# The mix of a pair of heads behind the scores of the next pair, four query tiles, and a last step with an order of its own

### What is the reference?

```python
q = (xq @ Wq.T).reshape(B, SQ, NUM_HEADS, HEAD_DIM)
kv = (xkv @ Wkv.T).reshape(B, SKV, 2, NUM_HEADS, HEAD_DIM)
k, v = (kv[:, :, 0], kv[:, :, 1])
att = jax.nn.softmax(jnp.einsum('bxhd,byhd->bhxy', q, k) * scale, axis=-1)
x = jnp.einsum('bhxy,byhd->bxhd', att, v).reshape(B, SQ, H)
...
x = x + _L0_xattn_ref(_layernorm(x, axis=-1), ctx_1024, L0_xattn_Wq, L0_xattn_Wkv, L0_xattn_Wout, L0_xattn_bout)
x = x + _L0_attn_ref(_layernorm(x, axis=-1), L0_attn_W_m, L0_attn_v_vec, L0_attn_W_proj, L0_attn_out_scale)
x = x + _L0_ffn_ref(_layernorm(x, axis=-1), L0_ffn_Wr, L0_ffn_W1, L0_ffn_W2)
```

### What was edited?

In every step the mix of pair gp-1 stands behind the scores of pair gp in TensorE's list, where the mix of pair gp stood at the end of its own period. ScalarE reads the mix of the pair before after the first exponential, no longer at the head of the period. The query tiles are four, and GpSimd fills them up to three pairs ahead. The 33rd step (pairs 124 to 127, from LATE on) leaves the lists: the transposes go into the three `proj` banks, which the projections no longer use, the scores of the next pair follow chunk by chunk behind the transposes of this one, and each engine has a written order.

```diff
+QRING = 4
+LATE = ALL_PAIRS - PERIODS
...
-PE_STEPS = [("scores", 0), ("turn", 0), ("keys", 0), ("probs", 0), ("turn", 1), ("keys", 1), ("probs", 1), ("probs", 2), ("turn", 2),
-            ("values", 0), ("probs", 3), ("turn", 3), ("values", 1), ("mix", 0)]
-ACT_STEPS = [("products", 0), ("turn", 0), ("exp", 0), ("exp", 1), ("exp", 2), ("keys", 0), ("turn", 1), ("exp", 3), ("high", 0),
+PE_STEPS = [("scores", 0), ("mix", 0), ("turn", 0), ("keys", 0), ("probs", 0), ("turn", 1), ("keys", 1), ("probs", 1), ("probs", 2), ("turn", 2),
+            ("values", 0), ("probs", 3), ("turn", 3), ("values", 1)]
+ACT_STEPS = [("turn", 0), ("exp", 0), ("products", 0), ("exp", 1), ("exp", 2), ("keys", 0), ("turn", 1), ("exp", 3), ("high", 0),
...
-        qb_hi = sb("qb_hi", [P, 2, P], F32R)
-        qb_lo = sb("qb_lo", [P, 2, P], F32R)
+        qb_hi = sb("qb_hi", [P, QRING, P], F32R)
+        qb_lo = sb("qb_lo", [P, QRING, P], F32R)
...
+        def probs_bank(gp, u):
+
+            return s_ps[:, u, :] if gp < LATE else proj[((gp - LATE) * SBANKS + u) % BANKS][:, :]
...
-            queries(0)
+            for gp in range(QRING - 1):
+                queries(gp)
             for gp in range(ALL_PAIRS):
-                if gp + 1 < ALL_PAIRS:
-                    queries(gp + 1)
+                if gp:
+                    pool.wait_ge(o_done, gp)
+                if gp + QRING - 1 < ALL_PAIRS:
+                    queries(gp + QRING - 1)
...
             def turn_probs(gp, u):
 
                 pe.wait_ge(exp_done, gp * SBANKS + u + 1)
+                if gp >= LATE:
+                    n = (gp - LATE) * SBANKS + u
+                    if n < BANKS:
+                        pe.wait_ge(low_done, len(USES))
+                    else:
+                        pe.wait_ge(e_lo_done, LATE * SBANKS + n - BANKS + 1)
...
-                        elif what == "mix" and gp >= 0:
-                            mix(gp)
+                        elif what == "mix" and gp >= 1:
+                            mix(gp - 1)
+            scores(LATE)
+            mix(LATE - 1)
+            for gp in range(LATE, ALL_PAIRS):
+                for u in range(SBANKS):
+                    turn_probs(gp, u)
+                    if gp + 1 < ALL_PAIRS:
+                        if u == 0:
+                            pe.wait_ge(qb_done, 8 * gp + 16)
+                        score(gp + 1, u)
+                mix(gp)
...
+            for gp in range(LATE, ALL_PAIRS):
+                exp(gp, 0)
+                exp(gp, 1)
+                products(gp - 1)
+                high(gp, 0)
+                exp(gp, 2)
+                high(gp, 1)
+                exp(gp, 3)
+                high(gp, 2)
+                high(gp, 3)
             products(ALL_PAIRS - 1)
...
+            for j in range(SBANKS):
+                maxima(LATE, j)
+            for gp in range(LATE, ALL_PAIRS):
+                for u in range(SBANKS):
+                    low(gp, u)
+                    if gp + 1 < ALL_PAIRS:
+                        maxima(gp + 1, u)
+            denominators(B - 1)
```

More of the change, by code:

```diff
@@ L363, in queries @@
             def queries(gp):
-                n, k, at = gp // PERIODS, gp % PERIODS, gp % 2
-                if gp >= 2:
-                    pool.wait_ge(o_done, gp - 1)
+                n, k, at = gp // PERIODS, gp % PERIODS, gp % QRING
                 pool.wait_ge(q_in[n % 2], 64 * (n // 2) + 64)
-                if gp >= 2:
-                    pool.wait_ge(s_done, (gp - 1) * SBANKS)
+                if gp >= QRING:
+                    pool.wait_ge(s_done, (gp - QRING + 1) * SBANKS)
                 for r in range(4):
@@ L394, in _ @@
                 p = gp % PAIRS
-                pool.wait_ge(qb_done, 8 * min(gp + 2, ALL_PAIRS))
+                pool.wait_ge(qb_done, 8 * min(gp + QRING, ALL_PAIRS))
                 pool.wait_ge(av_read, gp + 1)
@@ L445, in values, with score @@
                 mm.then_inc(filled, 1)
+            def score(gp, j):
+                n = width(j)
+                k = k2[:, KEY_SLOTS[gp // PERIODS, gp % PERIODS, j], 0:n]
+                pe.matmul(s_ps[:, j, 0:n], qb_hi[:, gp % QRING, :], k, start=True, stop=False)
+                pe.matmul(s_ps[:, j, 0:n], qb_lo[:, gp % QRING, :], k, start=False, stop=True).then_inc(s_done, 1)
             def scores(gp):
@@ L455, in scores @@
                         pe.wait_ge(e_lo_done, (gp - 1) * SBANKS + j + 1)
[L456 to L459, removed]
+                    score(gp, j)
             def turn_probs(gp, u):
                 pe.wait_ge(exp_done, gp * SBANKS + u + 1)
+                if gp >= LATE:
[4 more added lines that the diff above has]
+                        pe.wait_ge(e_lo_done, LATE * SBANKS + n - BANKS + 1)
                 for k, i in enumerate(CHUNKS[u]):
                     n = TOKENS[i]
-                    mm = pe.transpose(s_ps[0:n, u, k * P:(k + 1) * P], e[:, i * P:i * P + n], ident[:, :])
+                    mm = pe.transpose(probs_bank(gp, u)[0:n, k * P:(k + 1) * P], e[:, i * P:i * P + n], ident[:, :])
                 mm.then_inc(et_done, 1)
@@ L487, in _ @@
                 turn(n)
-            for s in range(STEPS):
+            for s in range(2 * B):
                 for i in range(PERIODS):
@@ L493, in _ @@
                             turn(turns[k])
-                        elif what == "keys" and s < 2 * B:
+                        elif what == "keys":
                             keys(s, i, k)
-                        elif what == "values" and s < 2 * B:
+                        elif what == "values":
                             values(s, i, k)
@@ L539, in prob_parts, with probs_out @@
             return whole + [(k, 1) for k, t in enumerate(tiles) if TOKENS[t] < P]
-        def probs_out(u, k, n):
+        def probs_out(gp, u, k, n):
             tok = TOKENS[CHUNKS[u][k]]
-            return s_ps[0:tok, u, k * P:(k + n) * P].rearrange("t (i x) -> t i x", x=SQ)
+            return probs_bank(gp, u)[0:tok, k * P:(k + n) * P].rearrange("t (i x) -> t i x", x=SQ)
         def probs_to(u, k, n, part):
@@ L587, in high @@
                 for k, n in prob_parts(u):
-                    ins = act.activation(probs_to(u, k, n, 0), probs_out(u, k, n), ACT.Copy)
+                    ins = act.activation(probs_to(u, k, n, 0), probs_out(gp, u, k, n), ACT.Copy)
                 ins.then_inc(e_hi_done, 1)
@@ L639, in low @@
                 for k, n in prob_parts(u):
-                    ins = dve.tensor_tensor(probs_to(u, k, n, 1), probs_out(u, k, n), probs_to(u, k, n, 0).bitcast(F32), ALU.subtract)
+                    ins = dve.tensor_tensor(probs_to(u, k, n, 1), probs_out(gp, u, k, n), probs_to(u, k, n, 0).bitcast(F32), ALU.subtract)
                 ins.then_inc(e_lo_done, 1)
```

### What does the profiler show before the change?

How to read it: one execution, slowest core, us unless ns; L and a number is a source line. 1 busy time by engine, 2 the same in 40 slices (tenths; PEclk the granted TensorE clock), 3 DMA queues, 4 the chain that set the end, 5 groups by cost and what they waited for, 6 DMA issues and landing times. The chain is left out here.

```text
span 2397.3 us, 41341 instructions
## 1 busy us (share of the span) xinstructions
PE 2257.1 (94%) x16124; PEld 2178.9 (91%) x16124; DVE 1313.0 (55%) x2655; ACT 1197.6 (50%) x3158; POOL 545.2 (23%) x1417
## 2 busy tenths in 40 slices
PE   7999999999999999999999999999999584599995
PEld 6999999999999999999999999999999353599995
DVE  5566666666666666666666666666665378200002
ACT  2465656566555656565656565665565330111110
POOL 1022222222222222222222222222222256100001
PEclk9999999999999999999999999999999897799998
DMA  5111111111011111111111111110100430477673
GB/s 211 43 41 27 43 30 36 31 35 38 28 38 32 44 28 41 30 43 27 41 30 41 30 36 31 35 38 28 38 19 4 141 124 0 140 251 255 242 260 100
DMA packets 96913, 163.49 MB, mean 68 GB/s; under 512 B 14912, under 2 KB 25664, under 8 KB 96592
## 3 DMA queue, kind: packets, MB, share of 16 engines
q1 hardware_dynamic: 90576, 149.83, 19.7%
q0 software_dynamic: 6144, 11.02, 2.0%
HBM read 145.02 MB, written 15.79 MB: 67 GB/s over the span
## 5 line engine op out<-in xcount | busy, mean ns | idle before, releaser
L423 PE MATMUL proj<-wkv_hi,cT_hi 128*128 128x256 f32 (+1 forms) x1664 | 490.4, 295 | 0.0
L621 DVE TENSOR_TENSOR k<-proj,k 64x384 fp32r<-64x384 f32 (+1 forms) x512 | 293.2, 573 | 347.8 <-ACT k L558 344.3
L425 PE MATMUL proj<-wkv_hi,cT_lo 128*128 128x256 f32 (+1 forms) x1664 | 469.9, 282 | 0.0
L424 PE MATMUL proj<-wkv_lo,cT_hi 128*128 128x256 f32 (+1 forms) x1664 | 469.6, 282 | 0.0
L423 PE MATMUL proj<-cT_hi,wkv_hi 128*128 128x384 f32 (+1 forms) x1024 | 370.2, 361 | 0.7 <-DVE cT_lo L616 0.6
L425 PE MATMUL proj<-cT_hi,wkv_lo 128*128 128x384 f32 (+1 forms) x1024 | 352.9, 345 | 0.0
L424 PE MATMUL proj<-cT_lo,wkv_hi 128*128 128x384 f32 (+1 forms) x1024 | 351.9, 344 | 0.0
L571 ACT ACTIVATE e<-s_ps,neg_max 128x384 f32<-128x384 f32 (+1 forms) x512 | 299.2, 591 | 87.4 <-DVE neg_max L635 78.4
L399 POOL TENSOR_TENSOR o<-av 128x64 f32<-128x64 f32 x128 | 40.9, 319 | 1314.4 <-PE s_ps L459 1268.6
L632 DVE TENSOR_REDUCE mx<-s_ps 128x1 f32<-128x384 f32 (+1 forms) x512 | 258.1, 566 | 108.8 <-PE s_ps L459 107.2
L423 PEld LDWEIGHTS proj<-wkv_hi,cT_hi 128*128 128x128 f32 (+1 forms) x1664 | 311.1, 187 | 0.7 <-DVE cT_lo L616 0.6
(11 more groups left out here) (176 smaller groups left out, 3456.5 us busy)
## 6 DMA issues: line engine op xcount, KB each, us to landing
w<-in_L_ffn_W_dram SPq DMA_DIRECT2D x64, 1024.0 KB, 7.7
ring<-in_ctx_dram SPq DMA_DIRECT2D x192, 256.0 KB
q<-q_dram POOLq DMA_DIRECT2D x128, 32.0 KB, 3.1
o_dram<-o SPq DMA_DIRECT2D x64, 64.0 KB, 1.7
ob<-o_dram SPq DMA_DIRECT2D x16, 256.0 KB, 3.7
disp<-zeros SPq DMA_DIRECT2D x1, 2560.0 KB, 16.3
xin<-disp SPq DMA_DIRECT2D x8, 320.0 KB, 7.3
eout<-y POOLq DMA_DIRECT2D x8, 320.0 KB, 3.1
```

The lines of the kernel that those rows point to most:

```text
L423: pe.matmul(out, w_hi, m_hi, start=first, stop=False)
L424: pe.matmul(out, w_hi, m_lo, start=False, stop=False)
L425: return pe.matmul(out, w_lo, m_hi, start=False, stop=last)
L621: ins = dve.tensor_tensor(keys_to(s, i, k, sub, 1), keys_out(s, i, k, sub), keys_to(s, i, k, sub, 0).bitcast(F32), ALU.subtract)
```

### How fast was the old version?

| | |
|---|---|
| time, median of 3 runs | 2398.99 us (2398.8 to 2399.89) |
| the profiled execution: time | 2399.02 us |
| the profiled execution: span | 2397.3 us |
| TensorE busy | 2257.1 us (94%) |
| VectorE busy | 1313.0 us (55%) |
| ScalarE busy | 1197.6 us (50%) |
| GpSimd busy | 545.2 us (23%) |
| TensorE busy, from 1860 to 1870 us of the span | 7.56 us of 10 |

### What happened to the run time?

The kernel needs nearly the same time, 0.26% less.

The changed kernel took 2391.6 us (median of 9 runs, 2389.3 to 2394.64) beside 2397.94 us for the kernel before (9 runs): 6.3 us less, a ratio of 0.9974 with a 95% interval of 0.9965 to 0.9982. It is faster by 0.26%, past the 0.2% line, though the interval reaches down to 0.18%. The runs of the changed kernel fall into two groups, four from 2389.3 to 2389.67 us and four from 2393.58 to 2394.64 us, and the median is the one run between them.

What follows compares the result with a forecast made beforehand. TensorE, never idle, was taken to bound the 32 steps with projections, and a loop through all engines the 33rd. Savings of 4.8 + 0.4 - 1.1 = about 4.2 us gave 2394.8 us, range 2391.8 to 2396.9.

Steps and rivals of the forecast that it cites:

- Nothing from the new lists in the 32 steps with projections, and 0.4 us at the start of the 33rd: Steps with projections: no gain, TensorE never idle; 33rd step: first maxima start up to 0.44 us earlier, without waiting for scores.
- A loop through all engines of some 6.9 us a pair: 33rd step: next exponential waits through ScalarE, last low part and maximum; 6.9 instead of 8.51 us, three intervals save 4.8 us.
- ScalarE's part: 33rd-step pair: ScalarE's own work of about 4.7 us plus an estimated 0.5 us waiting for the last transposes.
- The 1.7 us: 33rd-step pair: low part, maximum and negation on VectorE, about 1.7 us by the mean pieces of its profile rows.
- The last pair loses 1.1 us: End of 33rd step: high parts now stand between exponentials, so first exponential to read-out grows from 5.8 to about 6.9 us.
- Nothing from the four query tiles: Query tiles, four of them: expected to bring no gain, as long as no new wait appears.
- The strongest way to a slower end: Scores behind projections wait for the previous pair's last low part; 0.1 us in each of 124 periods costs 12 us, giving 2407 us.
- The base: Whole kernel: the time before the change, 2398.99 us, from which the forecast subtracted its gain of about 4.2 us.

### Why the prediction missed

Forecast were 2394.8 us, most likely within 0.2% of the kernel before, and a range from 2391.8 us up. Measured were 2391.6 us beside 2397.94 us. The direction and the main place were right, the size was 4.2 us where 6.3 us came.

**The main cause of the gain is the shorter pair in the 33rd step, where no projections cover the waits.** The time between first exponentials fell from 8.51 to 6.68 us, 5.5 us in three intervals. With the written order of that step, but the old lists in the steps before, the interval was 6.69 us at full clock and the kernel 4.3 us faster than before; with the new lists and without the written order it was 7.69 us and the kernel 3.4 us faster. The written order puts the mix behind the next pair's scores, and takes three of the four maxima out from behind the last low part; the lists do only the first of the two.

- *Nothing from the new lists in the 32 steps with projections, and 0.4 us at the start of the 33rd.* The first term failed, by 0.85 us. All four traces with the new lists came to the first exponential of the 33rd step about 1.4 us sooner after their first scores, the one with the old lists didn't. About 0.5 us of it is at the start of the step, close to the forecast 0.4: the mix no longer stands ahead of its first scores, and from the first matmul behind the projections to the exponential it took 4.31 us before and 3.78 after. The other 0.85 us lie between the first scores and the last projection. TensorE has the same 12795 matmuls there and the same single wait of 0.8 us, but they start closer: the eight score matmuls of a pair stand 180.8 ns apart in the mean before and 180.1 after, 0.64 us over 868 distances, and 0.25 us more come at the passages between scores, mix and projections. That an engine is never idle does not show that its work can't go faster. Why the scores stand closer stays open.
- *A loop through all engines of some 6.9 us a pair.* Right as a mechanism, but mis-sized by 0.2 us: the three intervals gave 5.5 us instead of 4.8. ScalarE's part took 5.14 us (forecast about 5.2, with an estimated 0.5 us for the last transposes that measured 0.37) and the way over low part, maximum and negation 1.54 us (forecast 1.7). The 1.7 us can't be redone from the mean pieces that it names, 0.43 us for a low part and 0.51 us for a maximum; the last chunk's pieces took 0.75, 0.61 and 0.16 us. That it came out so near was in part luck.
- *The last pair loses 1.1 us.* It lost 0.96 us in one trace. In a second trace of the same kernel it lost 1.77 us, with the granted clock at 0.51 at its end.
- *Nothing from the four query tiles.* In the 32 steps this held: with two tiles instead of four the kernel came to the 33rd step as soon, to 0.03 us. In the 33rd step it failed, though it is not why the gain was larger. The written order needs the queries of the next pair while this pair is still running. With two tiles GpSimd, in its order as written, lays them only after the read-out of the pair before, TensorE stood 4.01 us for them, and the kernel took 2407.1 us, 8.6 us more than before. No run has the four tiles by themselves.
- *The strongest way to a slower end, scores that wait for the last low part in each of 124 periods.* It did not come about: TensorE was busy 500.00 of 500 us in the steps, as before.
- *The base.* The forecast subtracted from 2398.99 us; in the runs beside the changed kernel the one before took 2397.94 us. With the measured difference of 6.3 us the forecast's base would have given 2392.7 us, inside the range. Single runs of the changed kernel lie 5.3 us apart, as much as the range is wide, and eight more runs of it had a median of 2393.43 us. On which side of the range's lower end the median fell was luck; that the gain was put too small by these terms, 0.85 us in the steps with projections and 0.7 us in the intervals, was not.

### What carries over to other kernels?

In a loop that keeps TensorE full, look at the step that has no filler: there the chain through the engines sets the pace, and moving work that the next iteration doesn't need (here the mix) behind work that it does need shortens it. Taking the next iteration chunk by chunk into this one leaves only the last chunk on the chain, but every input of the next iteration must then be ready one iteration ahead, on the slow engines too. And sum the chain from single pieces, the last chunk's, not from means.

### What was not expected of the hardware?

- TensorE's granted clock fell within the 33rd step, and not alike in two runs of one kernel: the last transposes and mix ran at 1.00 in one trace of the changed kernel and in stretches of 0.51 and 0.59 in the other, 6.76 against 7.57 us for the pair. In the kernel before it fell to 0.50 in the first and the third pair and not in the second, and that cost little there: 8.59 and 8.54 against 8.41 us.
- After the pause of 4.01 us with two query tiles the scores ran at 0.50.
- The first scores of the attention came anywhere from 94.74 to 97.42 us, and the two ends of this are two traces of one kernel.
- With TensorE busy without a gap, the order of its matmuls still moved their pace: 0.85 us over 12795 matmuls, the same in four traces to 0.03 us.
